# Score pass: ScalarE scales the mixer's keys head by head in place of VectorE

## The diff under test

ScalarE multiplies the mixer's keys by the inverse norms, in eight operations of 128x64 with a scale per partition, placed between store 2 and store 3 of a block. VectorE keeps the sums of squares, the norms and the reciprocal; it now waits, before the reciprocal, for the previous block's keys to be scaled. TensorE waits for eight increments per block.

```diff
+            def scale_mk(n):
+                act.wait_ge(S["rkv_ready"], n)
+                act.wait_ge(S["dots_done"], n)
+                for hd in range(MH):
+                    at = slice(hd * MD, (hd + 1) * MD)
+                    nc.scalar.activation(mks[:, at], mk_ps[:, at], ACT.Copy, scale=rkv[:, hd:hd + 1]
+                                         ).then_inc(S["mks_ready"], 1)
...
                     store(at[2], i, more)
+                    scale_mk(n)
                     store(at[3], i, more)
...
             def scale_mk(n):
                 dve.wait_ge(S["skv_ready"], n)
+                dve.wait_ge(S["mks_ready"], (n - 1) * MH)
                 nc.vector.reciprocal(rkv[:], skv[:]).then_inc(S["rkv_ready"], 1)
-                dve.wait_ge(S["rkv_ready"], n)
-
-                dve.wait_ge(S["dots_done"], n)
-                nc.vector.tensor_tensor(mks.rearrange("p (h d) -> p h d", d=MD),
-                                        mk_ps[:].rearrange("p (h d) -> p h d", d=MD),
-                                        rkv[:, :, None].broadcast_to([P, MH, MD]), ALU.mult
-                                        ).then_inc(S["mks_ready"], 1)
...
-                pe.wait_ge(S["mks_ready"], n)
+                pe.wait_ge(S["mks_ready"], n * MH)
```

## The program it belongs to

```python
# edges: 100000, nodes: 6250, 4 heads of 64
mod_k = K[src] + 0.2 * rel[:, None, :]
scores = jnp.einsum('ehd,ehd->eh', Q[dst], mod_k) / D ** 0.5
# mixer: 8 heads of 64
qkv = jnp.einsum('bnc,fc->bnf', x, Wqkv)
q, k, v = jnp.split(qkv, 3, axis=-1)
def _inst_norm_lastdim(t):
    mu = jnp.mean(t, axis=-1, keepdims=True)
    var = jnp.mean(jnp.square(t - mu), axis=-1, keepdims=True)
    return (t - mu) * jax.lax.rsqrt(var + EPS)
k = _inst_norm_lastdim(k)
v = _inst_norm_lastdim(v)
dots = jnp.einsum('bhnd,bhne->bhde', k, v)
```

## The kernel as it stood

| | |
|---|---|
| time, median of 3 | 2428.38 us (2427.39 to 2430.23) |
| span of the profiled execution | 2688.0 us |
| PE busy | 2053.3 us (76%) |
| DVE busy | 1812.8 us (67%) |
| ACT busy | 866.2 us (32%) |
| POOL busy | 1455.5 us (54%) |
| DMA | 649.78 MB, mean 242 GB/s |

### Its profile

The page is one execution under the profiler, slowest core; times in us unless marked ns, Lnnn a source line. Parts: engine busy times, 40 slices in busy tenths (PEclk is TensorE's granted clock), DMA queues, the critical chain, the costliest instruction groups (busy, mean ns, idle before and its releaser), DMA issues. The chain is left out here.

```text
span 2688.0 us, 50400 instructions
## 1 busy us (share of the span) xinstructions
PE 2053.3 (76%) x11356; PEld 1424.0 (53%) x11357; DVE 1812.8 (67%) x3157; ACT 866.2 (32%) x2796; POOL 1455.5 (54%) x1358
## 2 busy tenths in 40 slices
PE   8945666666666666665666679999987999969997
PEld 4523443443443344343344457777775556558886
DVE  6864677777777777777777878788878787441121
ACT  4530111101101111111111267777763555542221
POOL 4646556666566566566566237777766444113432
PEclk9976777777777777777777889999999999989999
DMA  6648888888888888888889958888864463375441
GB/s 217 224 149 258 272 283 285 282 295 285 287 286 289 288 284 289 287 283 289 291 281 288 248 206 291 280 280 276 281 216 136 143 224 132 120 275 181 167 159 61
DMA packets 388110, 649.78 MB, mean 242 GB/s; under 512 B 40234, under 2 KB 235950, under 8 KB 387924
## 3 DMA queue, kind: packets, MB, share of 16 engines
q1 hardware_dynamic: 200132, 277.43, 31.4%
q0 software_dynamic: 77824, 262.55, 31.1%
q10 hardware_dynamic: 110096, 109.07, 11.6%
HBM read 471.00 MB, written 178.83 MB: 242 GB/s over the span
## 5 line engine op out<-in xcount | busy, mean ns | idle before, releaser
L721 POOL DMA_INDIRECT s_kv<-kv_d,s_index x832 | 792.6, 953 | 528.7 <-issue 230.3
L867 PE MATMUL s_q_ps<-q,s_is_dst 128*128 x2496 | 426.5, 319 | 240.8 <-issue 217.0
L867 PEld LDWEIGHTS s_q_ps<-q,s_is_dst 128*128 128x128 bf16 x2496 | 262.0, 110 | 350.8 <-issue 279.0
L1362 PE MATMUL a_sum_ps<-a_w,a_is_dst 128*128 128x260 f32 x1760 | 403.1, 387 | 20.6 <-DVE sums L1333 11.9
L771 DVE TENSOR_TENSOR s_key<-s_kv,s_rel_ps 128x1024 f32<-128x1024 f32 x208 | 252.6, 1214 | 241.3 <-remote 233.4
L1275 POOL TENSOR_TENSOR a_w<-a_v,a_w 128x512 f32<-128x512 f32 x220 | 299.3, 1366 | 165.9 <-ACT a_w L1232 107.1
L1362 PEld LDWEIGHTS a_sum_ps<-a_w,a_is_dst 128*128 128x128 f32 x1760 | 328.0, 191 | 95.7 <-issue 25.1
L776 DVE TENSOR_TENSOR s_key<-s_key,s_q_ps 128x1024 f32<-128x1024 f32 x208 | 253.9, 1221 | 95.5 <-remote 76.2
L671 ACT COPY scores<-s_part 128x32 f32 (+1 forms) x104 | 22.6, 218 | 864.0 <-DVE s_part L781 716.2
L1248 ACT ACTIVATE a_w<-a_v,a_w 128x64 f32<-128x64 f32 x1100 | 285.7, 335 | 3.6 <-DMA a_v<-v_d 3.6
L1309 DVE SCALAR_TENSOR_TENSOR a_is_dst<-node_of,first_node,a_col_ps 128x256 f32<-128x256 f32 x440 | 208.6, 475 | 82.7 <-PE a_sum_ps L1362 64.9
(11 more groups left out here) (308 smaller groups left out, 2879.8 us busy)
## 6 DMA issues: line engine op xcount, KB each, us to landing
a_v<-v_d SPq DMA_DIRECT2D x440, 256.0 KB, 3.7
v_d<-s_kv ACTq DMA_DIRECT2D x208, 512.0 KB
s_local<-local_d SPq DMA_DIRECT2D x106, 256.0 KB
xh_d<-h_hid SPq DMA_DIRECT2D x24, 1024.0 KB, 7.5
s_kind<-type_d SPq DMA_DIRECT2D x212, 64.0 KB
s_kv<-kv_d,s_index POOLq DMA_INDIRECT x832
kv_d<-pkv SPq DMA_DIRECT2D x50, 256.0 KB, 2.0
wd<-in_L_ffn_Wd SPq DMA_DIRECT2D x8, 1024.0 KB, 11.9
```

Source lines behind the costliest of these rows:

```text
L721: nc.gpsimd.indirect_dma_start(out=kv[:, g * GROUP + b, :], out_offset=None, in_=R["kv"], in_offset=bass.IndirectOffsetOnAxis(ap=index[:, ...
L867: ins = nc.tensor.matmul(q_ps[b][:, u, :], is_dst[:, h, e], M["q3"][:, bass.ds(regs[g % GROUPS * GROUP + u], 1), j, :] .rearrange("p a c - ...
L1362: ins = nc.tensor.matmul(sum_ps[(g * PAIRS + k) % BANKS][:], is_dst[:, g % WRING, 2 * k + u, :], w[:, g % WRING, 2 * k + u, :], start=(u = ...
```

## Expected

The prediction took the score pass to be bound by VectorE's group, ScalarE's two stores and their DMA burst, not arithmetic. A loss of 0.2 us in each of 52 rounds, 10 us, gave 2438 us, range 2412 to 2470.

## On the chip

The kernel now needs 0.73% more time.

| | before | after |
|---|---|---|
| time, median | 2429.31 us (4 runs) | 2446.74 us (2446.38 to 2449.03, 4 runs) |
| ratio to before | | 1.0073, 95% interval 1.0061 to 1.0086 |

What follows compares the result with a forecast made beforehand.

Steps and rivals of the forecast that it cites:

- The path runs through VectorE's group, ScalarE's stores and the burst: Score pass, each 12.50 us half round: VectorE reduces, ScalarE issues two stores, VectorE resumes when their DMA burst has drained.
- The late second store loses 0.2 us a round: ScalarE's second store goes out near 1023 instead of 1020.5, partly covered by the first; 10 us over 52 rounds.
- TensorE's products start near 1023, and its query group ends just before VectorE wants it: absorbed, just: Mixer products start near 1023 instead of 1020.30; next query group ends near 1028.7, VectorE wants it at 1029.4; no loss.
- VectorE's relief is worth nothing by itself: VectorE loses 0.69 us of work after its group, where 2.98 us of idle follow; no gain.
- Eight operations take 2.2 to 2.6 us: ScalarE's eight 128x64 operations between the two stores, estimated at 0.27 to 0.33 us each.

## Afterwards

### Why the prediction came out as it did

**The main cause.** The kernel became slower because the mixer's keys reach TensorE 1.92 us later in each round (2.75 instead of 0.83 us after VectorE's reduction of group 1). VectorE had scaled them in one operation of 0.69 us right behind its reciprocal. ScalarE first copies the scores and issues a store, and then needs 1.74 us for eight operations. TensorE stands before the mixer's products meanwhile, and the queries of the following groups stand behind those products in its order. In a round of the unchanged kernel these queries were ready 1.25 us before VectorE wanted them; in the changed one VectorE stands idle for them 1.52 us a round. The loop of VectorE's group 1, keys, products, queries and VectorE's group 3 then takes 20.48 us, longer than the 20.15 us in which GpSimd issues a round's 16 gathers: 0.33 us in 52 rounds, 17.2 us of the 17.4 measured. In VectorE's row, from 400 to 1000 us, work fell by 0.7 us a round (18.8 to 18.1) and idle time rose by 1.0 us (1.4 to 2.4). With the same eight operations put ahead of the score copy and the stores, the kernel took 2430.87 us, ratio 1.0003: place, not amount, is what cost.

**"The path runs through VectorE's group, ScalarE's stores and the burst."** The prediction took a round to be held by the burst of DMA traffic that two stores of ScalarE set off. This is the step that failed. It was read from one execution whose rounds took 25 us; its span of 2688 us stood beside timed runs of 2428 us, and that gap of 260 us was written down and not used. A second profile of the same kernel, span 2430.9 us, has rounds of 20.15 us in which GpSimd issues a gather every 1.25 us and never waits more than 0.3 us. Cutting the bytes moved from 358 to 338 GB/s with the gathers left alone changed nothing (ratio 1.0002), and in the last stage gathers follow each other at the same 1.25 to 1.28 us with the DMA engines busy to 0.58. VectorE, busy for 93% of the stretch, isn't the floor either: with the scaling on ScalarE ahead of copy and stores its work fell by 21 of 600 us, and the round stayed at 20.10 us. The Trainium skill, in "Perfetto Trace Analysis", section "What "DMA-bound" means", lists the sequencer of the issuing engine, whose slices show descriptor generation, among the things that such a kernel can be bound on. By that rule, this trace agrees, with 0.95 us of issue and 0.30 us of gap for each gather of GpSimd.

**"The late second store loses 0.2 us a round."** The prediction put the whole loss on ScalarE's second store, held up by the eight operations. The kernel did get slower, but not for that reason. In the changed kernel the store goes out 1.4 us after VectorE's reduction, in the unchanged one 4.3 us after it, since there it waits for its gather to land (in the mean of the rounds 1.8 and 5.0 us). In the changed kernel it was even issued while the last six scalings still ran. With the scaling moved behind both stores the kernel took 2453.01 us, so nothing came back. With VectorE scaling as before and ScalarE busy for 3.01 us between the stores, it took 2428.55 us, ratio 1.000.

**"TensorE's products start near 1023, and its query group ends just before VectorE wants it: absorbed, just."** The prediction saw that the late keys push back TensorE's products and the queries behind them, and let the spare time of the round swallow this. The right chain was named, with its price set at zero, and what was mis-sized is the spare time. In the profile that it was read from, the queries are done at 1025.80 and VectorE takes them at 1029.44:

```profile
1023.06 2.74 PE L867 MATMUL s_q_ps<-q,s_is_dst 128*128 x12
...
1029.44 1.22 DVE L776 TENSOR_TENSOR s_key<-s_key,s_q_ps 128x1024 f32<-128x1024 f32 x1
```

That is 3.64 us to spare, but 2.98 us of it were VectorE's idle time before its key addition, which belongs to the slow execution (the trace calls the cause remote; of what that addition waits for, only the gathered rows were still out). In the changed kernel the queries are ready 8.29 us after VectorE's reduction, sooner than the 9.3 us forecast; but VectorE is free for them 6.9 us after it (8.40 less its wait of 1.52), and not 10.0 us. The second profile of the unchanged kernel tells the same in its own terms. Its spare time is 1.25 us. Against it stand the keys, 1.92 us later; the query products, 0.64 us longer (2.74 instead of 2.10 us, at a granted clock of 0.52 instead of 0.69, where 0.50 is 1.2 GHz); and VectorE, which, relieved of its 0.69 us, comes for the queries some 0.6 us sooner, so that the relief itself eats slack. Together: 1.92 + 0.64 + 0.6 - 1.25 = 1.9 us, close to the two waits of 0.47 and 1.52 us in VectorE's row. These are single rounds. In the mean over those from 300 to 1200 us the products are 0.3 us longer, VectorE comes 1.1 us sooner and the spare time is 1.5 us, which gives 1.8 us.

**"VectorE's relief is worth nothing by itself."** Right as far as the time goes: with the scaling on ScalarE but early, it is that of the kernel before. Within the changed kernel the relief isn't neutral, as said above.

**"Eight operations take 2.2 to 2.6 us."** They took 1.74 us from the start of the first to the end of the last, 0.22 us each. The eight overlap: each by itself lasts 0.325 us (median).

**The number.** 2438 us was forecast, 2446.74 us measured, inside the range. That it came near, and on the right side, is luck: the loss was sized for a store that is not late, and the chain that did cost was priced at zero.

### What to carry to other kernels

Lay the profiled span beside the timed median before reading a single row; if they differ by more than the runs do among themselves, the slack in that trace is that of another execution, and only orders and durations, not waits, can be used. When an operation moves to another engine, count where it lands in that engine's program order and who waits for its result, not how busy the engine is: here ScalarE was 23% busy in the stage (137.93 of 600 us) and the place of eight small operations was worth 16 us. And a relieved engine asks sooner for what comes next, which uses up the slack that was to absorb the delay.

### What the runs showed of the hardware

The clock took part in the loop. In one round of the unchanged kernel TensorE idles 5.42 us before the mixer's products, and the twelve query products behind them take 2.10 us at a mean granted clock of 0.69; in the changed kernel it idles 5.82 us and they take 2.74 us at 0.52, almost all at 1.2 GHz; with the scaling still later it idles 6.57 us and they take 2.07 us at 0.70. So more idle time did not mean slower query products: what differs is how much of them had run when the clock came back to 1.00. In the unchanged kernel that changes from round to round (1.8 to 2.7 us for the twelve), in the changed one hardly (2.72 us in the mean). Both slower kernels settled at the same 20.48 us a round (880.6 / 43 and 880.7 / 43), though their keys are 0.71 us apart; why they meet there was not tried. The Trainium skill, in "TensorE: Matmul & The Clock Gate", section "HAM oscillation — how this bites in real kernels", describes a loop in which each iteration's wait sends the clock down again. By that, this trace agrees: in the changed kernel the granted clock is 0.50 when the mixer's products start in each of the 43 rounds from 300 to 1200 us.

The DMA share of 1.00 to 1.01 was no sign of a limit by bytes: with 5% fewer bytes (the same packets) it stood at 0.99, at an unchanged pace.

A gather of GpSimd cost 1.25 us of its row, 0.95 us busy and 0.30 us of idle time that no other engine ended, whether the DMA share was 1.01 or 0.58. In the unchanged kernel this held the stage with GpSimd busy for 76% of it (454.65 of 600 us) and VectorE for 93%.

Why the first profiled execution ran at 25 us a round and 287 GB/s, where all later ones had 20.1 to 20.5 us and 338 to 358 GB/s, stays open.
